# A graph layer's own message term: one VectorE operation out of the PSUM bank in place of a ScalarE copy and a GpSimd sum

## The edit

For each message tile, one VectorE operation multiplies the own half in the PSUM bank by the degree and adds `base`. ScalarE's copy of that half and GpSimd's addition are gone; ScalarE still copies the other half. TensorE's next product in the bank waits for VectorE's operation as well as for ScalarE's copy. The operation stands ahead of VectorE's cast of the message, in the step after the product.

```diff
         def own_terms(eng, r, tile):
+            bank = side_bank(r.plan, "m", tile)
             i = r.plan.messages(tile)
             eng.wait_ge(*r.count("m32", i))
             eng.wait_ge(*r.count("self", i))
-            eng.tensor_tensor(base[:, tile, :], base[:, tile, :], copied(r.plan, "m", tile)[:, 0:D],
-                              ALU.add).then_inc(r.sems["base"], 1)
+            if r is ROUNDS[0] and tile == 0:
+                eng.wait_ge(s_degscaled, 1)
+            eng.scalar_tensor_tensor(out=base[:, tile, :], in0=bank[:, 0:D], scalar=deg_scaled[:, tile:tile + 1],
+                                     in1=base[:, tile, :], op0=ALU.mult, op1=ALU.add).then_inc(r.sems["base"], 1)
...
                 if at == 0:
                     if r.before:
                         pe.wait_ge(*r.count("m32" if r.before.own else "v32", 0))
+                        if r.before.own:
+                            pe.wait_ge(*r.count("base", 0))
                     return
...
                 elif before == "m":
                     pe.wait_ge(*r.count("m32", r.plan.messages(i)))
+                    pe.wait_ge(*r.count("base", r.plan.messages(i)))
...
                 if kind == "m":
                     done = plan.messages(i) - (0 if use >= 2 else 2 * len(plan.tails))
-                    act.wait_ge(*r.count("base", done))
                     act.wait_ge(*r.count("msglo", done))
...
                 copy_buffer_free(r, use)
-                if r is ROUNDS[0] and tile == 0:
-                    act.wait_ge(s_degscaled, 1)
-                nc.scalar.activation(m32[:, use % 2, 0:D], bank[:, 0:D], ACT.Copy, scale=deg_scaled[:, tile:tile + 1])
                 nc.scalar.copy(m32[:, use % 2, D:2 * D], bank[:, D:2 * D]).then_inc(r.sems["m32"], 1)
...
                 for tile in r.plan.piece_at(s, "m", 1):
+                    own_terms(dve, r, tile)
                     message_hi(r, tile)
                     if not r.plan.own:
                         message_lo(dve, r, tile)
-                        own_terms(dve, r, tile)
...
                     for tile in r.plan.piece_at(s, "m", 1):
                         message_lo(pool, r, tile)
-                        own_terms(pool, r, tile)
```

## What the kernel has to compute

```python
h = relu(layernorm(x)); x = x + attention(h, adj)      # 8 heads of 32
h = relu(layernorm(x)); x = x + messages(h, adj)

def messages(x, adj, W, b):
    Wi, Wj = W[:, :256], W[:, 256:]
    mi = x @ Wi.T            # the node's own half
    mj = x @ Wj.T            # the half that goes to neighbours
    deg = adj.sum(axis=1)
    return deg[:, None] * (mi + b) + adj @ mj
```

## The kernel as it stood

| what | value |
|---|---|
| time, median of 3 runs (lowest to highest) | 1362.36 us (1359.62 to 1365.11) |
| time of the profiled execution | 1361.55 us |
| its span | 1359.7 us |
| busy: PE | 1257.3 us, 92% |
| busy: DVE (VectorE) | 1176.4 us, 87% |
| busy: ACT (ScalarE) | 1126.0 us, 83% |
| busy: POOL (GpSimd) | 865.2 us, 64% |
| chain that ended last | PE 66%, DVE 10%, issue 9%, ACT 6%, DMA 4%, POOL 3% |

### Profiler output for the unedited kernel

The page is one execution under the profiler, slowest core; times in us unless marked ns, Lnnn a source line. Parts: engine busy times, 40 slices in busy tenths (PEclk is TensorE's granted clock), DMA queues, the critical chain, the costliest instruction groups (busy, mean ns, idle before and its releaser), DMA issues.

```text
span 1359.7 us, 33921 instructions
## 1 busy us (share of the span) xinstructions
PE 1257.3 (92%) x11846; PEld 857.4 (63%) x11846; DVE 1176.4 (87%) x2825; ACT 1126.0 (83%) x2171; POOL 865.2 (64%) x1212
## 2 busy tenths in 40 slices
PE   3689998999999998999989999899999999899987
PEld 2456755677557775577656776567755776566654
DVE  6699899898998889988899888988899888888873
ACT  4598888988898888988879888988879888798863
POOL 5656667765686666766667666766658656664562
PEclk9799999999999999999999999999999999999998
DMA  8596655666566755666566665666656676653331
GB/s 254 151 174 145 156 130 130 137 149 153 126 136 133 160 148 120 142 125 164 125 133 132 149 156 124 139 144 148 145 125 131 131 169 131 129 117 75 75 71 47
DMA packets 467081, 184.53 MB, mean 136 GB/s; under 512 B 361568, under 2 KB 456160, under 8 KB 466912
## 3 DMA queue, kind: packets, MB, share of 16 engines
q1 hardware_dynamic: 466336, 181.31, 59.5%
q10 hardware_dynamic: 576, 1.05, 0.4%
HBM read 64.82 MB, written 33.55 MB: 72 GB/s over the span
## 4 chain that ended last, share of the span: by engine, by line
PE 66%; DVE 10%; issue 9%; ACT 6%; DMA 4%; POOL 3%; SPq 1%; DVEq 0%; POOLq 0%; ACTq 0%
PE t_ps L738 18%; PE s_ps L727 12%; PE o_ps L760 10%; PE side_ps L890 8%; PE side_ps L810 4%; PE side_ps L869 4%; PE side_ps L841 3%; DVE probs L1156 3%; PE o_ps L766 2%; ACT probs L951 2%; DVE probs L1174 2%; DMA h_t<-h 2%; PE side_ps L856 2%; DVE probs_t L1165 1%; ACT probs_t L959 1%
## 5 line engine op out<-in xcount | busy, mean ns | idle before, releaser
L1156 DVE CUSTOM_DVE_ANT_0 probs<-s_ps,mask_add 128x1024 f32<-128x1024 f32 x504 | 614.9, 1220 | 117.2 <-PE s_ps L727 112.9
L951 ACT ACTIVATE probs<-probs,neg_max 128x1024 f32<-128x1024 f32 x504 | 581.0, 1153 | 110.0 <-DVE neg_max L1156 107.0
L1348 POOL TENSOR_TENSOR probs<-probs 128x256 f16<-128x256 f32 x504 | 348.8, 692 | 383.4 <-DVE probs L1174 383.4
L738 PE MATMUL t_ps<-ident,probs 128*128 128x128 f32 x3024 | 425.9, 275 | 43.5 <-ACT probs_t L959 28.1
L738 PEld LDWEIGHTS t_ps<-ident,probs 128*128 128x128 f32 x3024 | 352.3, 141 | 180.1 <-issue 71.7
L959 ACT COPY probs_t<-t_ps 128x512 f32<-128x512 f32 x512 | 295.7, 578 | 48.4 <-PE t_ps L738 40.7
L727 PE MATMUL s_ps<-k_op,q_op 128*128 128x512 f16 x1024 | 308.0, 383 | 6.7 <-DMA k_op<-qk_next 6.7
L1165 DVE COPY probs_t<-t_ps 128x256 f32<-128x256 f32 x512 | 211.0, 412 | 1.5 <-PE t_ps L738 1.4
L760 PE MATMUL o_ps<-probs_t,v_op 128*32 128x256 f32 x3072 | 206.9, 387 | 4.9 <-DVE o L1187 4.9
L1174 DVE CAST probs<-probs 128x256 f16<-128x256 f32 x504 | 175.4, 348 | 1.2 <-ACT probs L951 1.2
L727 PEld LDWEIGHTS s_ps<-k_op,q_op 128*128 128x128 f16 x1024 | 87.2, 98 | 93.6 <-DVE neg_max L1156 40.3
(11 more groups left out here) (96 smaller groups left out, 1379.3 us busy)
## 6 DMA issues: line engine op xcount, KB each, us to landing
x_in<-in_x SPq DMA_DIRECT2D x62, 256.0 KB, 3.0
probs_t<-probs SPq DMA_TRANSPOSE x512, 2.4
qk_other<-qk SPq DMA_DIRECT2D x32, 256.0 KB, 2.6
out<-base SPq DMA_DIRECT2D x32, 256.0 KB, 2.4
v_next<-m SPq DMA_DIRECT2D x24, 256.0 KB, 2.5
v_op<-v_next SPq DMA_DIRECT2D x16, 384.0 KB, 3.6
qk_next<-qk SPq DMA_DIRECT2D x24, 256.0 KB, 2.5
q_op<-qk_next SPq DMA_DIRECT2D x20, 256.0 KB, 4.1
```

Source lines behind the costliest of these rows:

```text
L738: mm = pe.transpose(t_ps[:, half, P * j:P * j + P], probs_of(u)[:, P * k:P * k + P], ident32[:, :])
L951: nc.scalar.activation(at, at, ACT.Exp, bias=neg_max[:, u:u + 1], scale=-1.0, accum_out=row_sum[:, u:u + 1]).then_inc(r.sems["exp"], 1)
L1156: nc.vector.tensor_tensor_reduce(out=probs_of(u), in0=s_ps[:, u % 2, :], in1=mask_add[:, 2 * qb + qt, :], scale=-1.0, scalar=3e38, op0=ALU ...
L1348: nc.gpsimd.tensor_tensor(probs16[:, u % 4, 1, :], probs_of(u)[:, KT * P:N], probs16[:, u % 4, 0, :], ALU.subtract).then_inc(r.sems["plo"], 1)
```

## A guess before measuring

No engine alone bounds the steady rounds; the late engine sets each step. About 6 us plus 3 to 6 us was written as plus 8 to 12; its lower end gave 1370 us, range 1356 to 1383.

## Timing with the edit

Slower: a run takes 0.8% more time than it did.

The kernel now takes 1372.57 us (1371.00 to 1373.45), against 1362.36 us before: 10.2 us more, a ratio of 1.008 with a 95% interval of 1.0066 to 1.0095. The profiled execution has a span of 1369.9 us.

The account below looks back on a forecast made before the run.

Parts of the forecast that it names:

- The first step: Side bank: the next product waits for VectorE's add behind mask and cast, starting 1.1 us later; 7 x 0.9, about 6 us.
- VectorE already waited for this product: At the output product following a message by one step: VectorE itself waits for it, and the next exponential already waited 0.80 us.
- The second step: Other 57 messages: 0.4 us more VectorE work, partly repaid by ScalarE's relief; net 0.05 to 0.1 us each, 3 to 6 us.
- the relief that the forecast counted on: Where TensorE waits for ScalarE's copy: ScalarE, losing 0.46 us per message, 29 us in all, pays back added VectorE work.
- The sum: Both costs over the run: plus 8 to 12 us, taken at its lower end, giving 1370 us.
- later slack takes some back: After the costly steps: later slack recovers some loss, so the lower end of plus 8 to 12 us was taken; no size.
- The price of VectorE's operation: VectorE at 64 messages: 0.42 us each, from a similar 128x256 scale-and-add out of a bank; about 27 us more work.
- The rival: VectorE's casts, 0.67 us beside GpSimd, shorten; ScalarE late in most message steps; 0.15 us a message back, about 1353 us; faster 0.16.

## Afterwards

### Why the prediction was right, and where it was off

The main cause of the 10.2 us is one wait. TensorE may not overwrite the message in the shared PSUM bank until VectorE's add has read it. In seven rounds an output product follows a message by one step, and in that step VectorE does its mask, a copy and a cast before the add. The product started about 1.2 us later, VectorE stood still behind it (15.6 us in all, before 8.3), and the step grew from 3.94 to 4.92 us; over the seven rounds these steps took 8.4 us more. With the add alone issued right behind the mask, for these seven messages, and nothing else altered, the step was 4.00 us and the kernel took 1361.97 us, as before the change (ratio 0.9999, 0.9987 to 1.0010). About 8 of the 10.6 us that this gave are the wait: runs of the two kernels at the same mean granted clock, 0.986, lie 8.1 us apart. With these seven messages done the old way the kernel took 1363.98 us.

VectorE's added work costs something at the other messages too. With the add issued early the traces still show 3.5 us more in the six steps from the output product's on, 2.9 us more at the end of the rounds and 0.9 us less between, 5.5 us in the run. It is hardly seen in the total because the tail of the run, after the last attention, became shorter by about as much (3.4 us with the whole change, 4.6 us with the add early).

- The first step, that the add stands behind mask and cast and the product waits about 1.1 us, seven times 0.9: held. The wait was 1.18 us in a typical round and the step grew by 0.98; the seven make 8.4 us against the forecast 6, mostly since one of the products ran at the lower clock behind its wait (2.67 us in place of 1.47). That VectorE already waited for this product before the change was misread: in the step that the forecast quotes, its residual add followed its message cast without a wait, and a wait there (0.89 us in a typical round) came only with the change.
- The second step, 0.05 to 0.1 us at each of the other 57 messages, 3 to 6 us: held in size and in kind. It measured the 5.5 us above, just under 0.1 us each. The exponential's waits for VectorE's mask grew from 107.0 to 126.0 us over the run, and the transposes' waits for ScalarE's copy fell from 28.1 to 23.6 us, the relief that the forecast counted on.
- The sum: terms of about 6 and of 3 to 6 us make 9 to 12, not the 8 to 12 that was written, and "later slack takes some back" was given no price. Most of what was taken back is the tail, which the forecast left out, and it wasn't slack. There the next message products now wait for VectorE's add (1.85 us), the idle stretch ahead of the last two sets of message products became shorter (1.23 in place of 3.73 us), and these sets took 1.47 and 1.46 us at 2.4 GHz where they had taken 2.74 and 2.77 us, at 1.2 GHz. All three kernels measured with the new operation in the tail have such a split wait and the fast products; the kernel before and the two others without it there have waits of 3.63 to 3.73 us and the slow ones. That the split is the reason is not tested by itself. The steps with a message cost 13.5 us in the trace (11.4 from the output product's step on, 3.0 at the rounds' ends, 0.9 back between), and the tail gave back 3.4. So the total came out near in part by luck: a first step that cost more than forecast and a gain that was left out cancel.
- The price of VectorE's operation, taken from a similar one at 0.42 us, was 0.476 us, 30.4 us in all. VectorE's busy time grew by 20 us, where 27 were forecast: six of the 64 sums had been VectorE's already (4.0 us), and the casts of the probabilities became shorter.
- The rival, that casts get shorter as GpSimd empties, was half there: the cast of the probabilities went from 348 to 334 ns. But the message cast went from 396 to 561 ns, as it now starts one operation later and runs beside GpSimd's next subtraction. It took away more than the other gave: 64 x 0.165 = 10.6 us of VectorE's time against 7.2.

The cost of the wait depends on the rest. In a kernel where only these seven messages were changed the step grew by the same 0.97 us, but the next steps gave 0.3 us a round back, and the kernel took only 1363.95 us, 2 us more than before at the medians and 4.6 us more in runs at the same clock. With no work moved, and the product held back by a wait for VectorE's cast alone, the step grew by 0.57 us and the next steps gave half of it back. Why the clock was higher in some kernels than in others (medians from 0.985 to 0.990) stays open beyond the tail.

### What to carry to other kernels

When a reader of a shared buffer moves to another engine, price the place in that engine's order, not only the operation: what stands ahead of it in the step is what the next writer waits for. The same 0.48 us operation, seven times, cost 8 us more here behind a copy and a cast than directly behind the mask. Add up gains and losses step by step over the whole trace, and compare runs at the same granted clock, before trusting a sum of medians: here 0.001 of mean clock went with about 1 us.

### What the runs showed of the hardware

The message cast (128x256, float32 to float16, on VectorE) took 0.28 to 0.29 us when GpSimd was idle at its start, and 0.36 to 1.25 us when a GpSimd operation was running. In all 13 such casts before and all 59 after, it ended 0.14 to 0.16 us after that operation of GpSimd's, so its length was set by how much of GpSimd's was left: 1.24 us when started 0.11 us into a subtraction of 1.20 us (before), 0.85 us when started 0.50 us into it (after). Its median over the run went from 0.29 to 0.59 us. The Trainium skill, "SBUF — State Buffer", section "Who interferes with whom", says that a VectorE cast can need the port pair that it shares with GpSimd, and that the one that comes second blocks. The casts here agree; the add, which has one input in PSUM and one in SBUF, did not slow in this way: its 61 executions out of this bank took 470 to 485 ns whatever GpSimd did.
